# Row sums of the softmax moved from ScalarE to VectorE in an eight-core cross-attention block, with other loads, a paired fold, a tiled tail and new program orders

**Profiler page.** One profiled execution on the slowest core, in us unless ns is written; L12 is line 12 of the kernel. 1 busy time (PEld: TensorE's weight loads), 2 busy tenths in 40 slices (PEclk: granted clock), 3 DMA queues, 4 the chain that ended last, 5 costly groups with the idle time before them and its releaser, 6 DMA issues.

```text
span 150.6 us, 3164 instructions; the slowest of 8 cores (147.3 to 150.6 us)
## 1 busy us (share of the span) xinstructions
PE 141.7 (94%) x1082; PEld 126.2 (84%) x1082; DVE 107.7 (72%) x279; ACT 116.3 (77%) x402; POOL 68.3 (45%) x76
## 2 busy tenths in 40 slices
PE   6968969999999999999999999999999999999971
PEld 2454958999998899999999999999999999998641
DVE  1047479797989989678877869887796975365642
ACT  3017346999999999898999899896978688576850
POOL 1020643791537359817292506761494954132100
PEclk9999999999999999999999999999999999999999
DMA  4827994000000000000000000000000000000012
GB/s 71 172 107 129 197 373 119 4 0 4 0 0 0 0 4 0 0 7 2 0 0 4 0 0 2 7 0 0 0 0 4 0 0 2 0 4 0 33 37 70
DMA packets 3151, 5.09 MB, mean 34 GB/s; under 512 B 608, under 2 KB 1760, under 8 KB 3136
## 3 DMA queue, kind: packets, MB, share of 16 engines
q1 hardware_dynamic: 2704, 4.38, 11.4%
q10 hardware_dynamic: 432, 0.53, 1.6%
HBM read 4.38 MB, written 0.52 MB: 33 GB/s over the span
## 4 chain that ended last, share of the span: by engine, by line
PE 82%; DMA 11%; DVE 3%; SPq 1%; issue 1%; ACT 0%; DVEq 0%
PE bank L372 19%; PE bank L313 14%; PE bank L314 13%; PE bank L315 13%; PE bank L412 9%; DMA w_qk<-wkT 6%; DMA raw<-kv_in 5%; PE bank L450 5%; PE bank L320 3%; PE bank L520 1%; PE bank L493 1%; PE bank L506 1%; PE bank L335 1%; PE bank L468 1%; DVE kv_st L1019 1%
## 5 line engine op out<-in xcount | busy, mean ns | idle before, releaser
L1413 POOL TENSOR_TENSOR probs<-probs,rsum 128x512 f32<-128x512 f32 x32 | 33.1, 1040 | 41.6 <-DVE rsum L1082 41.6
L781 ACT ACTIVATE probs<-bank,neg_max 128x128 f32<-128x128 f32 x128 | 46.2, 409 | 1.2 <-DVE neg_max L1075 1.1
L372 PE MATMUL bank<-kvT,tT 128*128 128x128 f32 x256 | 34.0, 276 | 0.0
L372 PEld LDWEIGHTS bank<-kvT,tT 128*128 128x128 f32 x256 | 31.9, 191 | 1.2 <-issue 0.2
L781 ACT ACTIVATION_READ_ACCUMULATOR probs<-bank,neg_max 128x1 f32 x128 | 31.6, 250 | 0.0
L1087 DVE TENSOR_TENSOR pt_lo<-bank,pt_hi 128x512 fp32r<-128x512 f32 x32 | 21.4, 681 | 6.7 <-ACT pt_hi L788 6.5
L762 ACT ACTIVATE tT<-bank 128x512 f32<-128x512 f32 x29 | 18.4, 634 | 5.1 <-PE bank L315 4.7
L1075 DVE TENSOR_REDUCE neg_max<-bank 128x4 f32<-128x512 f32 x32 | 21.9, 685 | 0.6
L313 PE MATMUL bank<-latT_hi,a_hi 128*128 128x256 f32 x64 | 19.9, 310 | 1.9 <-DVE tT L1061 1.3
L788 ACT ACTIVATE pt_hi<-bank 128x512 fp32r<-128x512 f32 x32 | 19.6, 630 | 1.5 <-PE bank L412 1.2
L1070 DVE TENSOR_TENSOR bank<-bank,mask_add 128x256 f32<-128x256 f32 x32 | 13.6, 426 | 9.6 <-PE bank L372 9.5
(11 more groups left out here) (101 smaller groups left out, 275.3 us busy)
## 6 DMA issues: line engine op xcount, KB each, us to landing
w_qk<-wqT ACTq DMA_DIRECT2D x2, 256.0 KB, 7.0
raw<-kv_in SPq DMA_DIRECT2D x2, 256.0 KB, 7.7
w_qk<-wkT SPq DMA_DIRECT2D x2, 256.0 KB, 8.4
w_vo<-wvT SPq DMA_DIRECT2D x1, 512.0 KB, 8.1
w_vo<-wo SPq DMA_DIRECT2D x1, 512.0 KB, 9.8
raw<-kv_in SPq DMA_DIRECT2D x1, 512.0 KB, 11.0
x<-x_in SPq DMA_DIRECT2D x1, 512.0 KB, 11.4
out<-raw SPq DMA_DIRECT2D x3, 128.0 KB, 1.9
```

The lines of the kernel that those rows point to most:

```text
L372: mm = pe.matmul(sc_bank[h][:, n * P:(n + 1) * P], tT[:, g % 2, k, 2 * c:2 * c + 2, :].rearrange("p h q -> p (h q)"), kvT[:, g % 2, k, :], ...
L781: mm = act.activation(probs[:, e, c, :], sc_bank[h][:, n * P:(n + 1) * P], ACT.Exp, bias=neg_max[:, e, c:c + 1], accum_out=sums[:, e, c:c ...
L1413: pool.tensor_tensor(v, v, rsum[:, s % 2, HB * h:HB * (h + 1)].unsqueeze(2).to_broadcast([P, HB, KV]), ALU.mult).then_inc(probs_done, 1)
```

**Timings so far.**

- measured time, median of 3 runs: 151.87 us (151.66 to 152.87)
- span of the profiled execution (slowest core): 150.6 us
- all cores: 147.3 to 150.6 us, granted clock 0.995 to 1.000
- PE busy: 141.7 us, 94%
- ScalarE (ACT) busy: 116.3 us, 77%
- VectorE (DVE) busy: 107.7 us, 72%
- GpSimd (POOL) busy: 68.3 us, 45%
- exp (L781), 128 instructions: 46.2 us, mean 409 ns
- read of exp's accumulator, 128 instructions: 31.6 us, mean 250 ns
- scaling of the probabilities (L1413), 32 instructions: 33.1 us, idle before it 41.6 us for rsum
- chain that ended last: PE 82%, DMA 11%, DVE 3%

**Reference program.**

```
x = x + tanh(g_xattn) * xattn(ctx, layernorm(x))       # x: 128 x 64 x 128
x = x + tanh(g_ffn)   * ffn(layernorm(x))

def xattn(features, latents):                          # 16 heads of 64
    x, lat = layernorm(features)*gm+bm, layernorm(latents)*gl+bl
    q = lat @ Wq ; kv = concat([x, lat])               # 64 + 64 rows
    sim = (q * 64**-0.5) @ (kv @ Wk).T                 # per head, masked over features
    return (softmax(sim) @ (kv @ Wv)) @ Wo
def ffn(x):
    return gelu(x @ U1 @ V1 + b1) @ U2 @ V2 + b2       # 128 -> 32 -> 512 -> 32 -> 128
```

**Patch.**

1. Softmax sums: exp has no accumulator; VectorE reduces each half's 128 x 512 probabilities (`sum_half`, 32 times) before the reciprocal.
2. Loads: the first group's keys come as two halves of 64 partitions on two queues; each input is laid out in memory without gaps, the mask already repeated for all partitions; the second group's keys are issued after the first half of Wk has landed, ahead of the rows.
3. The fold of Wv and Wo runs in pairs, two matmuls of 64 rows on the two halves of the array alternating (`fold_pair`), as that of Wq and Wk did already. The second fold of A now runs after the first transposes, and the ten matmuls on ones around those are gone; 18 are left of 22 at the start.
4. The last group's two tiles go through the feed-forward one by one with plain fp32 matmuls: U1 repeated four times gives R for four row groups, and V1's four chunks then run on 32 rows each (`r_of_tile`, `h_of_tile`, `gelu_of_tile`). Two small weight loads are added for it.
5. Two VectorE operations on a few variances change form (tensor_scalar to one with two tensor inputs).
6. Banks are assigned anew, and every engine's list of calls is in a new order.

```diff
-                                        bias=neg_max[:, e, c:c + 1], accum_out=sums[:, e, c:c + 1])
+                                        bias=neg_max[:, e, c:c + 1])
...
+            def sum_half(s, h):
+                dve.wait_ge(exp_done, 2 * s + h + 1)
+                heads = slice(HB * h, HB * (h + 1))
+                dve.tensor_reduce(sums[:, s % 2, heads], probs[:, s % 2, heads, :], AX_X, ALU.add).then_inc(sums_done, 1)
+
             def rsum_half(s, h):
-                dve.wait_ge(exp_done, 2 * s + h + 1)
+                dve.wait_ge(sums_done, 2 * s + h + 1)
...
-            sp.dma_start(raw[:, 0:GB, :], kv_in[:, 0:GB, :]).then_inc(raw_in[0], 16)
+            sp.dma_start(raw[0:P // 2, 0:GB, :], kv_first[0:P // 2, :, :]).then_inc(raw_in[0], 16)
...
-            for n in range(2):
-                sp.wait_ge(wqk_in[n], 32)
...
+            sp.wait_ge(wqk_in[0], 32)
+            sp.dma_start(mask_u8[:, :, :].rearrange("p b f -> p (b f)"), mask).then_inc(mask_in, 16)
+            sp.dma_start(raw[:, GB:2 * GB, :], kv_second).then_inc(raw_in[1], 16)
             sp.dma_start(row[:, :, :], rows).then_inc(rows_in, 16)
...
+            def fold_pair(banks, m, left, right):
+
+                for j in range(4):
+                    c = 4 * m + j
+                    for n in range(2):
+                        rows_of = slice(DH * n, DH * (n + 1))
+                        mm = pe.matmul(banks[n][:, j * P:(j + 1) * P], left[rows_of, c, :], right[rows_of, c, :],
+                                       start=True, stop=True)
+                return mm
...
+            def r_of_tile(i):
+
+                if i == NG - 1:
+                    pe.wait_ge(tile_w_in, 32)
+                pe.wait_ge(xT_tile_done, i - NG + 2)
+                pe.matmul(XT_BANKS[i][:, P:2 * P], u1_4, xT_tile[:, (i + 1) % 2, :], start=True, stop=True).then_inc(r_done, 1)
+
...
+            def h_of_tile(i):
+
+                pe.wait_ge(r_tile_done, i - NG + 2)
                 for c in range(FC):
...
+                    rows_of = slice(RANK * c, RANK * (c + 1))
+                    mm = pe.matmul(H_TILE_BANKS[i - NG + 1][c][:, 0:P], v1_4[rows_of, :], r_tile[rows_of, (i + 1) % 2, :],
+                                   start=True, stop=True)
+                mm.then_inc(h_done[i], 1)
...
             pe.wait_ge(ones_done, 1)
             keep_warm(WARMING)
...
-            keep_warm(KEPT_WARM)
+            a_fold(0)
             kv_transposes(0)
-            keep_warm(KEPT_WARM)
+            pe.wait_ge(a_lo_done, 1)
+            a_fold(1)
             t_first(0)
...
-                dve.tensor_scalar(kv_w[:, g % 2, :], kv_mv[:, g % 2, :, 1], var_mul[:, 0:1], var_add[:, 0:1],
-                                  ALU.mult, ALU.add).then_inc(ln_var, 1)
+                dve.scalar_tensor_tensor(kv_w[:, g % 2, :], kv_mv[:, g % 2, :, 1], var_mul[:, 0:1], var_add[:, :],
+                                         ALU.mult, ALU.add).then_inc(ln_var, 1)
```

More of the change, by code:

```diff
@@ L179, in flamingo_gated_block @@
         sc_bank, tr_bank, u_bank, t_bank, y_bank = bank[0:2], bank[2:4], bank[4:6], bank[6], bank[7]
[L180 to L190, removed]
+        WARM_BANK = bank[7]
+        FOLD_A = [bank[n] for n in (0, 1, 3, 0)]
+        T0_BANKS = [bank[n] for n in (4, 5, 6, 7, 1, 2, 3, 4)]
+        T0_ON_DVE = (1, 3, 7)
+        KVT_BANKS = [bank[n] for n in (2, 6, 5, 7)]
+        FOLD_B = [bank[n] for n in (5, 7, 4, 6)]
+        XT_BANKS = [bank[n] for n in (1, 7, 0, 7, 7)]
+        YN_BANKS = [bank[n] for n in (6, 6, 0)]
+        Y_LAST = [bank[n] for n in (6, 1)]
+        H_BANKS = [(bank[2], bank[6]), (bank[3], bank[4]), (bank[5], bank[6])]
+        H_TILE_BANKS = [[bank[n] for n in (1, 0, 3, 4)], [bank[n] for n in (6, 1, 0, 7)]]
+        O_BANKS = [bank[n] for n in (2, 5, 2, 3, 4)]
         raw_in = [sem(f"raw_in{n}") for n in range(3)]
@@ L264, in flamingo_gated_block @@
         r_lo_done = sem("r_lo_done")
-        h_done = sem("h_done")
+        xT_tile_done = sem("xT_tile_done")
+        r_tile_done = sem("r_tile_done")
+        tile_w_in = sem("tile_w_in")
+        h_done = [sem(f"h_done{n}") for n in range(NG + 1)]
         s_done = sem("s_done")
         s_out = sem("s_out")
-        gelu_done = sem("gelu_done")
+        gelu_done = [sem(f"gelu_done{n}") for n in range(NG + 1)]
         o_done = sem("o_done")
@@ L315, in split3, with a_fold, b_fold @@
                 return pe.matmul(dst, w_lo, m_hi, start=False, stop=last)
[L317 to L321, removed]
+            def fold_pair(banks, m, left, right):
[6 more added lines that the diff above has]
+                return mm
+            def a_fold(m):
+                pe.wait_ge(wqk_in[m], 32)
+                fold_pair(FOLD_A[2 * m:2 * m + 2], m, w_qk[:, 0, :, :], w_qk[:, 1, :, :]).then_inc(fold_a, 1)
+            def b_fold(m):
+                if m == 0:
+                    pe.wait_ge(wvo_in, 32)
+                fold_pair(FOLD_B[2 * m:2 * m + 2], m, w_vo[:, 0, :, :], w_vo[:, 1, :, :]).then_inc(fold_b, 1)
             def kv_transposes(g):
@@ L352, in t_first @@
                     pe.wait_ge(a_lo_done, p // 2 + 2)
[L354 to L358, removed]
+                t_pair(T0_BANKS[p], 0, p).then_inc(t0_done, 1)
             def scores(s, h):
                 g, k = s // GB, s % GB
[L362 to L368, removed]
+                if k == 0:
+                    if g == 0:
+                        heads = range(HB * (h + 1))
+                        pe.wait_ge(t0_out_act, sum(p not in T0_ON_DVE for p in heads))
+                        pe.wait_ge(t0_out_dve, sum(p in T0_ON_DVE for p in heads))
+                    else:
+                        pe.wait_ge(t_out, NC * (g - 1) + HB * (h + 1))
+                    if h == 0:
+                        pe.wait_ge(kvT_out, 2 * g + 2)
                 wait(pe, exp_done, 2 * (s - 1) + h + 1)
@@ L379, in t_beside @@
                     pe.wait_ge(latT_lo_done, g + 1)
[L381 to L390, removed]
+                wait(pe, t_out, NC * (g - 1) + p)
                 t_pair(t_bank, g, p).then_inc(t_done, 1)
@@ L457, in x_transposes @@
                 pe.wait_ge(xhat_done, i + 1)
[L460 to L467, removed]
+                for t, tile in enumerate(tiles_of(i)):
                     mm = pe.transpose(XT_BANKS[i][:, t * P:(t + 1) * P], xhat[:, tile, :], ident[:, :])
@@ L511, in ffn_out @@
                 pe.wait_ge(s_out, i + 1)
[L514 to L521, removed]
-                mm.then_inc(o_done, 1)
[L524 to L536, removed]
+                for t, tile in enumerate(tiles_of(i)):
+                    left = s_sb[:, i % 2, t * P:(t + 1) * P] if i < NG - 1 else s_tile[:, (i + 1) % 2, :]
+                    mm = pe.matmul(O_BANKS[i][:, GT + t * P:GT + (t + 1) * P], left, v2_sb[:, :], start=True, stop=True)
+                mm.then_inc(o_done, 1)
             def keep_warm(n):
                 for _ in range(n):
-                    pe.matmul(y_bank[:, :], ones[:, 0:P], ones[:, :], start=True, stop=True)
+                    pe.matmul(WARM_BANK[:, :], ones[:, 0:P], ones[:, :], start=True, stop=True)
             pe.wait_ge(ones_done, 1)
             keep_warm(WARMING)
-            for m in range(2):
-                pe.wait_ge(wqk_in[m], 32)
-                for j in range(4):
-                    for n in (2 * m, 2 * m + 1):
-                        mm = fold(FOLD_A[n], n, j, w_qk[:, 0, :, :], w_qk[:, 1, :, :])
-                        if j == 3:
-                            mm.then_inc(fold_a, 1)
-            keep_warm(KEPT_WARM)
+            a_fold(0)
             kv_transposes(0)
-            keep_warm(KEPT_WARM)
+            pe.wait_ge(a_lo_done, 1)
+            a_fold(1)
             t_first(0)
@@ L570, in _ @@
+            pe.wait_ge(t0_out_dve, 2)
             b_fold(0)
-            b_fold(1)
+            scores(1, 0)
+            pe.wait_ge(kvT_out, 4)
             t_beside(1, 0)
-            scores(1, 0)
             t_beside(1, 1)
-            b_fold(2)
             scores(1, 1)
+            scores(2, 0)
+            t_beside(1, 2)
+            pe.wait_ge(t0_out_act, 4)
             p_transposes(0, 0)
+            t_beside(1, 3)
+            scores(2, 1)
+            scores(3, 0)
+            pe.wait_ge(t0_out_act, 5)
@@ L593, in _ @@
-            p_transposes(1, 1)
-            p_transposes(2, 0)
-            t_beside(1, 7)
-            kv_transposes(2)
+            pe.wait_ge(b_lo_done, 1)
+            kv_transposes(2)
+            t_beside(1, 6)
+            scores(4, 0)
+            p_transposes(1, 1)
+            t_beside(1, 7)
+            p_transposes(2, 0)
+            pe.wait_ge(kvT_out, 6)
+            u_half(0, 1)
+            scores(4, 1)
+            u_half(1, 0)
+            t_beside(2, 0)
             p_transposes(2, 1)
@@ L598, in _ @@
             u_half(1, 1)
-            scores(4, 0)
+            t_beside(2, 1)
+            p_transposes(3, 0)
             u_half(2, 0)
```

(291 more changed lines are left out.)

680 lines of the change are left out of this document (316 added, 364 removed).

**Predicted.** The prediction took TensorE to bound the kernel from about 25 to 140 us, with a chain of waits 82% PE. It summed 151.9 - 6.2 us of savings + 3.5 for VectorE = 149.2 us, between 145.5 and 153.3.

**Effect.** Slower: a run takes 3.0% more time than it did.

The changed kernel takes 156.96 us (median, 156.78 to 157.10) where the kernel before takes 152.37 us on the same chip: a ratio of 1.0305, 95% interval 1.0273 to 1.0337. It is 4.6 us slower.

The account below looks back on a forecast made before the run.

Parts of the forecast that it names:

- The start: At the kernel's start: dropping ten matmuls on ones saves 1.5 us; the 1.31 us wait for VectorE should go too.
- VectorE becomes as scarce as TensorE: In the middle: 32 reductions add 19 us to VectorE; waits in its fixed order reach scores or U, costing 3.5 us.
- Taking the accumulator reads from ScalarE shortens nothing by itself: In the middle: removing 31.6 us of accumulator reads from ScalarE gains nothing by itself, as the matmuls stay the same.
- The paired fold: In the fold of Wv and Wo: 4.0 us falls to the 2.1 of an equal-sized paired fold, 1.9 us less.
- The tail: In the last group's feed-forward: single tiles shorten the path of GELUs, splits and low parts by about 1.5 us.
- The way to the other side: VectorE bounds the whole middle at some 92%, costing 8 to 9 us, about 154 us; slower by over 1% had 0.23.
- two stretches that needed 42 of 40 us: 40 to 60 and 80 to 100 us: some 13 more reductions bring VectorE from 34.7 to about 42 of 40 us.

**Why the prediction was wrong.**

**The outcome.** The forecast was 149.2 us and a faster kernel; it took 156.96 us against 152.37, a ratio of 1.0305. Two losses outweigh what the change wins. The one that the forecast left out, and the largest that a single edit removes, is a collision of GpSimd and VectorE at 16 to 21 us: with GpSimd's passes over the first group's rows started after VectorE's standardising of the second group, and nothing else changed (below: with the collision gone), the kernel took 153.58 us, 3.4 of the 4.6 us less, and the ratio to the kernel before fell from 1.0305 to 1.0052. The other is the middle: between 35 and 130 us TensorE loses 7.7 instead of 2.6 us (time gone by, less the usual spacing of its matmuls), and only a part of that has a cause that was shown.

**The start was to give 2.8 us: 1.5 for ten matmuls on ones, 1.31 for a wait behind the second group's keys.** This step failed: the changed kernel was 2.4 us ahead at 15 us and 1.4 us behind at 35 us. The wait of 1.31 us for VectorE did go with the earlier load, and the first scores started 4.7 us sooner (17.5 instead of 22.2 us). But the new GpSimd list runs four passes over the first rows just when VectorE standardises the next keys. Four operations that took 1.11 us took 4.68, each stretched to about a pass of GpSimd, and TensorE stood 2.53 us for the keys. I had read the new GpSimd list for its content and not for what runs beside it on VectorE. The Trainium skill, SBUF — State Buffer, section "Who interferes with whom", says that a tensor_scalar on VectorE from and to SBUF can enter a mode that takes the port pair shared with GpSimd, an exclusive lock that makes the later one block for a whole instruction. The trace agrees: four operations, 4.68 us, beside passes of 1.29, 1.27, 0.61 and 1.26 us, and 1.12 us once the passes were moved. The same section has tensor_reduce never contend on this chip; that agrees too, the reductions of the sums from SBUF took 678 ns, those of the maximum from PSUM 677.

**The clock.** Between 20 and 25 us the mean granted clock was 0.73 on the slowest core, with 3.4 us at the lower of the two levels (0.5, 1.2 GHz), after TensorE had stood 2.53 us. It is not the main cause: over the four runs the cores that kept the full clock had a mean span of 154.4 us, the others 154.9, so it costs about 0.5 us, which belongs to the collision's 3.4: in the execution profiled with the collision gone no core fell to the lower clock at that place.

**VectorE becomes as scarce as TensorE, for 3.5 us.** The direction was right and both sizes were too small. The reductions were priced at 0.6 us each, 19 us, though the 32 of equal size for the maximum were busy for 21.9; they took 21.5. VectorE went from 76.8 to 89.9 of 95 us and TensorE lost 5.1 us more there. Only part of it is VectorE's time: with the 32 reductions cut to 8 columns the changed kernel gained 1.4 us (1.2 with the collision gone), and TensorE still lost 6.4 us in the middle (6.2 with it gone). The other 3.5 us or so stand mostly ahead of scores, about 4 us of loss there against 0.4 before, where TensorE waits until exp has freed the bank. From the start of scores to the end of exp it now takes 6.72 us instead of 5.27, on average over sequences 3 to 12, and between that end and the next scores in the bank there are 0.50 us of slack instead of 1.38.

**Sums and order are one choice.** I had priced the sums as if the order were neutral. Four kernels say otherwise: old order with accumulator 152 to 153 us, old order with VectorE's sums 160.0, new order with accumulator 165.2, new order with VectorE's sums 157.0. In the old order the sums cost 6.9 us, 5.9 of them VectorE's time, since with the reductions cut to 8 columns it took 154.1; in the new order the accumulator is the dearer of the two by 8.2 us. What exactly in the new lists costs the last 3.5 us is open. Ten scores calls one place later made the kernel without the collision 3.3 us slower, each maximum directly behind its mask 4.3 us (5.4 without the collision): each single move only changed what TensorE waited for. The new bank assignment was not tried by itself.

**Taking the accumulator reads from ScalarE shortens nothing by itself.** Right: in the old order, with the sums moved and cut to 8 columns, the kernel took 154.1 us, not less than before. The relief was also smaller than its row. The reads were listed at 31.6 us, but ScalarE's busy time fell only from 116.3 to 105.4 us, because a read overlaps the next exp: a half's four exps took 1.45 us with reads and 1.16 without, on average, and 32 times 0.29 us is 9.3. VectorE paid 21.7 us (107.7 to 129.4) for it.

**The paired fold, 1.9 us less.** Right in size where the clock was full: the 32 matmuls took 2.3 us with the collision gone, against 4.0, so 1.7 us. On the slowest core of the changed kernel they took 3.2 us, as the first half ran at the lower clock; the two cores that kept the full clock had 2.3.

**The tail, 1.5 us less.** Right: from the end of the last product of U with B to the end of the span it took 12.5 us before (138.1 to 150.6) and 11.0 after (144.1 to 155.1). This gain lasts to the end.

**The way to the other side.** It was named, VectorE bounding the middle at some 92% busy and 154 us, but given too little weight: two stretches that needed 42 of 40 us should have made it the likeliest case. Its size was not met either: VectorE was 95% busy in the middle, which cost 5.1 us and not 8 to 9, and the time lies beyond 154 us by the collision, which no term of the sum had.

**What to carry to other kernels.**

Before work is moved to another engine, take its price as the change of busy time and not as the sum of rows: here 10.9 us freed on ScalarE cost 21.7 us on VectorE, which went from 76.8 to 89.9 of the middle's 95 us. When programs are reordered, lay GpSimd's passes beside VectorE's operations from and to SBUF; one wait that keeps them apart was worth 3.4 us. An order fitted to one set of durations is no neutral frame for an experiment: undoing one part in it made the kernel 8.2 us slower, while adding that part alone to the old order made that one 6.9 us slower. Test a part in both orders.

**What the runs showed that I had not expected.**

- An accumulator read of 250 ns costs about 73 ns in place: 0.29 us more for a half with four exps.
- VectorE's operations that read SBUF stretch beside GpSimd in other places too: the subtraction that gives the latents' low part takes 0.43 us by itself and, on the slowest core, 0.99 to 1.20 beside a GpSimd pass of 1.3 us (mean 934 ns, 703 before), and one 32x512 subtraction takes 1,426 ns beside two scalings of the probabilities (682 before, beside none).
- More slack for one engine can make a kernel slower by the path of the others: the maxima brought forward on VectorE did not let exp start earlier against its scores, and cost 4 to 5 us through the low parts.
